# Last sums and norms of a decoder layer on other engines, mask read from PSUM, a new order

### Which function is being tuned?

```python
# x: 64 x 128 x 128, ctx: 64 x 120 x 128, mask: 64 x 120, all float32
def attn(x):                          # a linear recurrence over the sequence
    h = einsum('btd,ed->bte', x, w_in) + b_in
    state = sigmoid(a) * state + b * h_t          # for every t
    return einsum('btd,ed->bte', states, w_out) + b_out
def xattn(x):                         # attention to a masked context
    s = einsum('bph,bqh->bpq', x, ctx)
    p = softmax(s * m) * m;  alpha = p / (sum(p) + 1e-13)
    return relu(einsum('bph,oh->bpo', alpha @ ctx, map_W) + map_b)
def ffn(x):                           # 75% of the 128 tokens go through a block
    top = top_k(einsum('bld,d->bl', x, w_router), 96)
    return x with rows top replaced by gelu(x[top] @ w_block)
x = x + attn(layernorm(x))
x = x + xattn(layernorm(x))
x = x + ffn(layernorm(x))
```

### What does the change do?

The relu and the sum with the stream of groups 13 to 17 become one operation on VectorE (sum_here). The third norm of groups 12 and 13 goes to GpSimd (two passes of its own), that of groups 15 to 17 to VectorE (norm_here); group 14 stays on ScalarE. For groups 15 to 17 ScalarE copies the router's column alone and takes the Gelu straight from PSUM; their separate Gelu goes. The predicated copy reads its mask from PSUM, and the second ranking has a bank of its own. The last chunk of four sequences is cut into two of two. The first loads, the first steps of each engine and the steps behind the loop are put in a new order; in the loop the same steps follow each other in a rotated list.

```diff
 EARLY = 13
-CHUNKS = [(0, 8), (8, 16), (16, 24), (24, 32), (32, 40), (40, 48), (48, 52), (52, 56), (56, 60), (60, 64)]
+CHUNKS = [(0, 8), (8, 16), (16, 24), (24, 32), (32, 40), (40, 48), (48, 52), (52, 56), (56, 60), (60, 62), (62, 64)]
 EARLY_CHUNKS = 6
-SUM_HERE = 18
-NORM_HERE = 18
+DIRECT = 15
+SUM_VECTOR = (13, 14, 15, 16, 17,)
+NORM_VECTOR = (15, 16, 17,)
+NORM_POOL = (12, 13,)
 EPS = 1e-5
 TINY = 1e-13
...
 
+        def wait_gelu(eng, c):
+
+            if groups_to(c) > DIRECT:
+                wait_group(eng, gate_ready, groups_to(c) - 1)
+            else:
+                eng.wait_ge(gelu_ready, c + 1)
+
         def add_stream(eng, ops, c):
 
             if c < EARLY_CHUNKS:
                 eng.wait_ge(picked, c + 1)
             else:
-                eng.wait_ge(gelu_ready, c + 1)
+                wait_gelu(eng, c)
             ops.tensor_tensor(result(c), result(c), stream(c), ALU.add).then_inc((finished if c < EARLY_CHUNKS else summed)[c], 1)
...
             load_tokens(0)
+            load_mask()
             load_tokens(1)
+            load_tokens(2)
             load_bias()
-            load_mask()
-            load_tokens(2)
+            load_context(0)
+            store_mask()
             load_tokens(3)
-            load_map()
-            store_mask()
-            load_context(2)
-            load_context(1)
-            load_context(0)
+            load_tokens(4)
             load_mask_rows(0)
             load_mask_rows(1)
-            load_tokens(4)
+            load_context(1)
+            load_map()
...
             def sum_x2(g):
-                if not has(g) or g >= SUM_HERE:
-                    return
-                wait_group(pool, att_clipped, g)
+                if not has(g) or g in SUM_VECTOR:
+                    return
+                pool.wait_ge(att_clipped, 1 + sum(n not in SUM_VECTOR for n in range(g)))
                 nc.gpsimd.tensor_tensor(rows(xs, g), slot(att, g), rows(xs, g), ALU.add).then_inc(x2_ready, 1)
 
             def keep(g):
                 wait_group(pool, xn3_turned, g)
-                nc.gpsimd.tensor_tensor(rows(xn3, g), rows(xs, g), rows(xn3, g), ALU.add).then_inc(kept_ready, 1)
+                nc.gpsimd.tensor_tensor(rows(xn3, g), rows(xs, g), rows(xn3, g), ALU.add).then_inc(kept_ready[g], 1)
+
+            def norm_pool(g):
+                if g + TRAIL < NG:
+                    wait_root(pool, rstd_ready, g, LN3)
+                else:
+                    pool.wait_ge(late_roots, g + TRAIL - NG + 1)
+                step = 2 * NORM_POOL.index(g)
+                mean = stat(bn, g, LN3)[:, :, 1].unsqueeze(2).broadcast_to([P, size(g), D])
+                nc.gpsimd.tensor_tensor(rows(xn3, g), rows(xs, g), mean, ALU.subtract).then_inc(xn3_pool, 1)
+                pool.wait_ge(xn3_pool, step + 1)
+                nc.gpsimd.tensor_tensor(rows(xn3, g), rows(xn3, g), stat(rstd, g, LN3).unsqueeze(2).broadcast_to([P, size(g), D]),
+                                        ALU.mult).then_inc(xn3_pool, 1)
...
+            centre2(15)
             mask_context(17)
-            centre2(15)
-            sum_x2(13)
             centre2(16)
+            norm_pool(12)
             add_bias(17)
-            sum_x2(14)
+            norm_pool(13)
             centre2(17)
             keep(13)
-            sum_x2(15)
-            sum_x2(16)
             late_root(18)
             late_root(19)
-            sum_x2(17)
             keep(14)
+            late_root(20)
             pool_add(1)
-            late_root(20)
             pool_add(3)
+            pool_add(5)
             keep(15)
             keep(16)
-            pool_add(5)
             keep(17)
...
-                nc.scalar.activation(rows(gate, g), wide[:, 0:size(g), 0:D + 1], ACT.Copy).then_inc(gate_ready, 1)
+                if g < DIRECT:
+                    nc.scalar.activation(rows(gate, g), wide[:, 0:size(g), 0:D + 1], ACT.Copy).then_inc(gate_ready, 1)
+                else:
+                    nc.scalar.activation(rows(gate, g)[:, :, D], wide[:, 0:size(g), D], ACT.Copy)
+                    nc.scalar.activation(rows(gate, g)[:, :, 0:D], wide[:, 0:size(g), 0:D], ACT.Gelu_apprx_tanh).then_inc(gate_ready, 1)
...
             def norm3(g):
-                if not has(g) or g >= NORM_HERE:
+                if not has(g):
                     return
...
             def clip_attended(g):
-                if not has(g) or g >= SUM_HERE:
+                if not has(g) or g in SUM_VECTOR:
                     return
...
+            norm3(14)
+            copy_x1(17)
+            copy_probs(16)
+            exponentials(17)
             copy_mapped(17)
-            guess(17)
-            copy_probs(16)
-            copy_x1(17)
             copy_x2(13)
-            clip_attended(15)
-            norm3(14)
-            exponentials(17)
-            clip_attended(16)
+            copy_probs(17)
             load_gelu()
-            copy_probs(17)
             gelu(0)
+            gelu(1)
             copy_x2(14)
-            gelu(1)
-            clip_attended(17)
             gelu(2)
             copy_gate(13)
-            norm3(15)
-            copy_gate(14)
             gelu(3)
             copy_x2(15)
+            copy_gate(14)
             gelu(4)
-            norm3(16)
+            gelu(5)
             copy_gate(15)
-            norm3(17)
+            gelu(6)
             copy_x2(16)
-            gelu(5)
+            gelu(7)
+            copy_gate(16)
             copy_x2(17)
-            copy_gate(16)
-            gelu(6)
             copy_gate(17)
-            gelu(7)
-            gelu(8)
-            gelu(9)
...
+            def keep_here(g):
+                wait_group(dve, xn3_turned, g)
+                nc.vector.tensor_tensor(rows(xn3, g), rows(xs, g), rows(xn3, g), ALU.add).then_inc(kept_ready[g], 1)
+
+            def select(c):
+
+                (lo, hi), part = CHUNKS[c], int(c >= EARLY_CHUNKS)
                 dve.wait_ge(dropped_turned, part + 1)
-                nc.vector.tensor_copy(droppedT[:, lo:hi], rank_ps[:, 2 * part + 1, 0:hi - lo]).then_inc(drop_ready, 1)
-
-            def select(c):
-
-                lo, hi = CHUNKS[c]
                 if c < EARLY_CHUNKS:
-                    dve.wait_ge(gelu_ready, c + 1)
-                    dve.wait_ge(drop_ready, 1)
+                    wait_gelu(dve, c)
                 else:
                     dve.wait_ge(summed[c], 1)
-                    dve.wait_ge(drop_ready, 2)
-                    dve.wait_ge(kept_ready, groups_to(c) - EARLY)
-                chosen = droppedT[:, lo:hi].bitcast(mybir.dt.uint32).unsqueeze(2).broadcast_to([P, hi - lo, D])
+                    for g in range(START.index(lo), groups_to(c)):
+                        dve.wait_ge(kept_ready[g], 1)
+                first = START[PARTS[part][0]]
+                chosen = rank_banks[part][:, 1, lo - first:hi - first].bitcast(mybir.dt.uint32).unsqueeze(2).broadcast_to([P, hi - lo, D])
                 nc.vector.copy_predicated(result(c), chosen, xn3[:, lo:hi]).then_inc(picked if c < EARLY_CHUNKS else finished[c], 1)
...
+            sum_here(13)
             stats2(16)
-            scale_attended(13)
             newton(15)
+            stats3(13)
             maximum(15)
+            scan(17)
             invert(14)
             scale_attended(14)
-            stats3(13)
-            scan(17)
             newton(16)
+            sum_here(14)
             sum_x1(17)
+            stats3(14)
             stats2(17)
             maximum(16)
             gather(0)
-            stats3(14)
+            newton(17)
             invert(15)
             rank(0, 0, 1)
             scale_attended(15)
             rank(0, 1, 2)
-            newton(17)
+            sum_here(15)
             rank(0, 2, 3)
+            maximum(17)
+            rank(0, 3, 4)
+            stats3(15)
+            rank(0, 4, 5)
             invert(16)
-            rank(0, 3, 4)
-            maximum(17)
-            rank(0, 4, 5)
+            rank(0, 5, 6)
             scale_attended(16)
-            rank(0, 5, 6)
-            stats3(15)
-            rank(0, 6, 8)
+            rank(0, 6, 7)
+            sum_here(16)
+            late_shift(18)
+            rank(0, 7, 8)
+            invert(17)
+            rank(0, 8, 9)
+            scale_attended(17)
             stats3(16)
-            rank(0, 8, 9)
-            late_shift(18)
-            invert(17)
-            pick_rows(0)
-            scale_attended(17)
+            sum_here(17)
+            norm_here(15)
             select(0)
+            stats3(17)
+            select(1)
             late_shift(19)
-            select(1)
-            stats3(17)
+            vector_add(0)
+            late_shift(20)
+            norm_here(16)
             select(2)
-            vector_add(0)
             select(3)
-            late_shift(20)
+            norm_here(17)
+            vector_add(6)
             select(4)
-            vector_add(2)
-            vector_add(4)
```

(214 more changed lines are left out.)

14 lines of the change are left out of this document (2 added, 12 removed).

### What did one profiled run look like?

The page is one execution under the profiler, slowest core; times in us unless marked ns, Lnnn a source line. Parts: engine busy times, 40 slices in busy tenths (PEclk is TensorE's granted clock), DMA queues, the critical chain, the costliest instruction groups (busy, mean ns, idle before and its releaser), DMA issues. The chain is left out here.

```text
span 167.8 us, 3221 instructions
## 1 busy us (share of the span) xinstructions
PE 131.4 (78%) x940; PEld 115.6 (69%) x940; DVE 145.8 (87%) x392; ACT 126.1 (75%) x311; POOL 116.7 (70%) x118
## 2 busy tenths in 40 slices
PE   1077999798998999999999999999998468605100
PEld 1056678688888898898988989898896357504000
DVE  3487899999999999999999999997879969999990
ACT  3322356487999999999999999999999996846100
POOL 4239679699499696796967869667434569995700
PEclk9999999999999999999999999999999655555555
DMA  3667857474526434142120210000000000070896
GB/s 99 166 178 190 217 173 217 160 226 137 183 74 142 122 99 128 27 143 73 50 91 30 59 40 23 2 0 2 0 4 0 0 0 0 29 223 4 260 285 205
DMA packets 17855, 17.03 MB, mean 102 GB/s; under 512 B 1967, under 2 KB 16047, under 8 KB 17839
## 3 DMA queue, kind: packets, MB, share of 16 engines
q1 hardware_dynamic: 17263, 16.77, 34.3%
q10 hardware_dynamic: 576, 0.07, 0.3%
HBM read 12.52 MB, written 4.32 MB: 100 GB/s over the span
## 5 line engine op out<-in xcount | busy, mean ns | idle before, releaser
L846 DVE BATCH_NORM_STATS2 bn<-xs 128x6 f32<-128x256 f32 x96 | 35.6, 419 | 3.6 <-DMA xs<-in_x 3.2
L459 POOL TENSOR_TENSOR xs<-att,xs 128x512 f32<-128x512 f32 (+1 forms) x18 | 21.4, 1189 | 24.2 <-ACT att L637 24.2
L629 ACT ACTIVATE xn<-xs,shift,rstd 128x128 f32<-128x128 f32 x64 | 26.6, 498 | 3.5 <-DVE shift L813 2.5
L600 ACT ACTIVATE probs<-s_ps,negmax,rstd 128x120 f32<-128x120 f32 x64 | 23.9, 455 | 4.1 <-DVE negmax L890 4.0
L1172 PEld LDWEIGHTS wide<-block_in,xn3T 128*128 128x128 f32 x128 | 19.8, 226 | 9.5 <-issue 6.2
L1172 PE MATMUL wide<-block_in,xn3T 128*128 128x129 f32 x128 | 21.6, 318 | 3.4 <-ACT xn3T L616 1.4
L443 POOL TENSOR_TENSOR xs<-xs,bias 128x512 f32<-128x512 f32 (+1 forms) x18 | 20.7, 1154 | 1.7 <-DVE bias L786 1.7
L821 DVE TENSOR_TENSOR_SCAN yT<-decay_row,h_ps 128x512 f32<-128x512 f32 (+1 forms) x18 | 19.6, 1089 | 1.2 <-PE h_ps L1108 1.2
L423 POOL TENSOR_TENSOR xn<-xs,rstd 128x512 f32<-128x512 f32 (+1 forms) x18 | 17.0, 946 | 5.0 <-DVE rstd L806 4.9
L433 POOL TENSOR_TENSOR c_masked<-cT_in,mask_all 128x480 f32<-128x480 f32 (+1 forms) x18 | 19.8, 1098 | 1.0 <-DMA mask_all<-masks 1.0
L1118 PE MATMUL o_ps<-w_outT,yT 128*128 128x128 f32 x128 | 18.4, 286 | 2.1 <-DVE yT L821 2.1
(11 more groups left out here) (77 smaller groups left out, 274.9 us busy)
## 6 DMA issues: line engine op xcount, KB each, us to landing
xs<-in_x SPq DMA_DIRECT2D x14, 256.0 KB, 6.6
cT_in<-in_cT SPq DMA_DIRECT2D x14, 240.0 KB, 3.2
mask_all<-masks SPq DMA_DIRECT2D x14, 240.0 KB
out<-gate SPq DMA_DIRECT2D x6, 512.0 KB, 4.0
out<-gate SPq DMA_DIRECT2D x4, 256.0 KB, 3.5
xs<-in_x SPq DMA_DIRECT2D x4, 128.0 KB, 3.5
cT_in<-in_cT SPq DMA_DIRECT2D x4, 120.0 KB, 2.3
mask_all<-masks SPq DMA_DIRECT2D x4, 120.0 KB
```

Source lines behind the costliest of these rows:

```text
L459: nc.gpsimd.tensor_tensor(rows(xs, g), slot(att, g), rows(xs, g), ALU.add).then_inc(x2_ready, 1)
L600: last = nc.scalar.activation(probs[:, g % U, j], s_view[:, j], ACT.Exp, bias=negmax[:, g % V, j:j + 1], scale=stat(rstd, g, LN2)[:, j:j + 1])
L629: last = nc.scalar.activation(rows(xn3, g)[:, j], rows(xs, g)[:, j], ACT.Identity, bias=stat(shift, g, LN3)[:, j:j + 1], scale=stat(rstd, ...
L846: last = nc.vector.bn_stats(pair, rows(xs, g)[:, j:j + 2].rearrange("p j d -> p d j"))
```

### How long did it take before?

| | |
|---|---|
| time, median of 3 runs | 169.44 us (169.31 to 169.7) |
| profiled execution: time, span | 169.61 us, 167.8 us |
| busy: TensorE, VectorE, ScalarE, GpSimd | 131.4, 145.8, 126.1, 116.7 us |
| stores of 512 KB and 256 KB, issue to landing | 4.0 us, 3.5 us |

### What was predicted before the run?

From 120 us to the last select VectorE was taken to set the time. 169.4 + 4.5 - 3 - 2 - 1 = 167.9 us, and somewhat more gain from the new order: 167.4 us, range 164.5 to 170.3 us.

### Did it help?

New time over old: 0.987, so faster.

| | before | after |
|---|---|---|
| time, median | 169.38 us (4 runs) | 167.12 us (4 runs) |
| ratio | | 0.987, 95% interval 0.9832 to 0.9908 |
| profiled execution: time, span | 169.61, 167.8 us | 166.68, 164.5 us |
| first scores gathered (VectorE, 48 sequences) | 126.31 us | 124.30 us |
| last scores gathered | 155.48 us | 148.18 us |

The kernel became 2.26 us faster, by medians. The profiled execution of after was the fastest of its four, so its trace shows a little more than that (2.93 us). The table cuts the traces at two marks that both kernels have: up to the gather of the first scores 2.01 us are gained, from there to VectorE's last end 1.81 us (37.33 against 35.52 us), and the last store gives 0.52 us back.

The account below looks back on a forecast made before the run.

Parts of the forecast that it names:

- 3 + 2 + 0.5 - 4.5: Tail from 120 us: 3 us idle recovered, 2 us earlier last scores and lighter contention, 0.5 us new order, 4.5 us added work.
- The earlier mask load gives about 1 us: Front: GpSimd waits for the mask until 7.17 us before the first scaling; loading it earlier gives about 1 us.
- The last scores come some 4 us earlier; 2 us for this and lighter contention: Tail: last root ahead of GpSimd's stream adds, shift earlier and cheaper, last scores some 4 us earlier; counted as 2 us.
- Five sums at 2.8 us, eight norms at 2 us: Tail, work added to VectorE: five sums from GpSimd 2.8 us together, eight 128x128 norms from ScalarE about 2 us.
- 3 us of idle time are recoverable: From 120 us VectorE idles 4.34 us, much of it behind hops through ScalarE and GpSimd; 3 us taken as recoverable.
- ScalarE's relief lies off VectorE's queue: Tail: ScalarE's relief and the fused Gelu lie off VectorE's queue; no gain counted for them.
- The strongest way to the other side: Tail: idle time stays, 4.5 us of added work comes through; with small savings 171.4 us; chance of slower 0.25.

### Why was the prediction right?

The time was forecast at 167.4 us and came at 167.12 us, on the forecast side. That it came so close is partly luck: by the forecast's sum the front was to give 1.0 us and the tail 1.0 us (3 + 2 + 0.5 - 4.5), measured alone they gave 1.66 and 0.6 us, and several terms were mis-sized with errors that cancelled.

- **Main cause.** Two gains that add up. The new front alone (loads and first steps on all engines, old tail) took 167.68 us against 169.54 us, by the ratio of the runs 1.66 us less (1.3 to 2.1 us); the new tail alone (old front) took 168.85 us, 0.6 us less (0.1 to 1.0 us); both together 2.2 us less (1.6 to 2.8 us). About three quarters of the gain are the front.
- **"The earlier mask load gives about 1 us."** The size was short (1.66 us for the whole front) and the reason not enough. The mask's load moved alone made the kernel slower, 170.18 us: GpSimd's first scaling came earlier, but VectorE takes its list in order and stood 2.15 us before the statistics of the third group, whose tokens now landed later, with the second group's root behind them. With that root moved ahead of these statistics as well, the kernel took 168.57 us, 1.0 us less than the kernel before. So the larger part of what held the front was an operation that waits for a load, put ahead of one whose data were there; moving the root without the mask's load was not tried, and 0.7 us of the front stay open.
- **"The last scores come some 4 us earlier; 2 us for this and lighter contention."** They came 7.3 us earlier, 5.3 us of it beyond the front's 2.0 us, and the contention did not get lighter where it was expected to: the last shift took 2.14 us beside a stream add of GpSimd, as it had taken 2.13 us. The root ran ahead of that add, but its shift on VectorE did not. Contention got lighter at the predicated copies, which the forecast had not counted: beside a GpSimd operation one took 2.04 us before, and 1.32 us after, with its mask in PSUM.
- **"Five sums at 2.8 us, eight norms at 2 us."** The sums took 3.7 us (one of them 1.55 instead of 0.7 us beside GpSimd's norm), the norms 4.1 us, 2.44 us of it in the last two, beside a stream add. In all VectorE has about 3 us more to do over nearly the same work (59.13 against 56.10 us), and not the 7.8 us of these thirteen operations: from the first scores on the stream adds on it took 8.3 instead of 9.8 us, the predicated copies 10.3 instead of 11.2 us, and the copies of the mask are gone; the rest is small steps.
- **"3 us of idle time are recoverable."** In the stretch that the forecast used (from 120 us on in the kernel before) the size was good: of VectorE's 4.34 us of idle time 0.98 us were left. Over a longer one, from 100.50 us in the kernel before, 4.84 of 7.04 us went, and this carries the tail. The reason was half right. The waits were put down to the hops through ScalarE and GpSimd, but in the forecast's stretch VectorE waited 2.1 us for TensorE (1.3 us for scores, 0.8 us for attention products), 1.3 us for roots on GpSimd, and 0.3 us for a sum. In the kernel after, over the longer stretch, only 0.6 us of waits for another engine are listed. The new order closes these gaps, and it needs the sums on VectorE: with them back on ScalarE and GpSimd in this order, VectorE waited 3.9 us for them and the kernel took 172.21 us, about 5 us more. The clock of TensorE is a second candidate for a part: the wait of 0.8 us before 136.01 us in the kernel before ended with four attention products that took 1.20 us at the lower level of the granted clock (0.50 from 132 to 136 us), where four took 0.61 us in the kernel after. No run parts the two.
- **Left out of the sum.** The end after VectorE's last operation grew from 4.16 to 4.68 us in the span, and by another 0.4 us outside it, of which no run shows the cause. Inside the span the final chunk of four sequences is now stored in two parts, and the last four stores are issued one behind the other, as the timeline of the DMA queue in the kernel after shows; the last of them is issued at 161.2 us, 1.4 us after VectorE's last operation had ended.

```profile
157.97 3.72 SPq L360 DMA_DIRECT2D out<-gate  x4
```

- **"ScalarE's relief lies off VectorE's queue."** Right as far as it was tried. In the 25.81 us ahead of the first scores ScalarE was busy 25.35 us before and 23.28 us after, and the lead of the new kernel did not grow there: 2.25 us at a maximum in the loop (98.71 against 100.96 us), 2.01 us at the first scores. The norms of groups 15 to 17 back on ScalarE changed nothing that four runs show (166.98 us). The fused Gelu and the mask read from PSUM were not tried by themselves.

The strongest way to the other side, in which the idle time stays and the added work comes through, did not happen: 7.04 us of VectorE's idle time over the longer stretch became 2.20 us.

### What carries over to other kernels?

At the start of a pipeline look on each engine for the operation that waits for a load and has ready work behind it in the list; moving a load forward without moving that operation can cost time, because another load lands later. When the engine that sets the end is the only one without room, count its idle time and its work in the same stretch: taking over another engine's small steps pays as long as the waits that vanish are longer than the steps, and a step that only trades its own time for a wait can stay where it is. A new order and the place of an operation have to be tested together; here the new order with the five sums back on ScalarE and GpSimd took 172.21 us, 2.6 us more than the old kernel.

### What did the runs show of the hardware?

An operation of VectorE that runs beside a GpSimd operation can take the whole length of the latter, however small it is: the shift of two values a partition took 2.14 us beside an add of GpSimd, and 0.14 us a microsecond earlier without one. An add of 128x1024 took 1.21 us on VectorE when it began ahead of GpSimd's, which then took 3.14 us, and 3.22 us when GpSimd's 2.17 us began first. The rankings beside GpSimd's adds of 128x512 were not slowed: their maxima stayed at 0.28 us. By these rows the three stream adds given to GpSimd lost VectorE 2.14 - 0.14 = 2.0, 2.44 - 0.59 = 1.85 and 3.22 - 1.21 = 2.0 us, each more than the 1.21 us that the add takes on VectorE; a kernel without them was not tried.

The Trainium skill, page "SBUF — State Buffer", section "Who interferes with whom", says that a VectorE instruction with two inputs in SBUF contends with a GpSimd instruction that reads SBUF, and that whichever comes second is blocked fully. The trace agrees for the shift and the adds: 2.14 against 0.14 us, and 3.22 against 1.21 us.

A predicated copy and a GpSimd operation hold each other up in the kernel before, where its mask lies in SBUF, and not in the kernel after, where it reads the mask from PSUM. With the mask in SBUF a copy of 128x1024 took 2.04 us, against 1.31 us without a GpSimd operation beside it, and a GpSimd add of 128x512 that began with a copy took 2.37 instead of 1.27 us. With the mask in PSUM a copy and such an add side by side took 1.32 and 1.36 us. The place of the mask was not changed by itself. The two pairs, before and after:

```profile
140.26 2.04 DVE L930 COPY_PREDICATED gate<-droppedT,xn 128x1024 f32<-128x1024 uint32 x1
138.75 2.37 POOL L463 TENSOR_TENSOR xn<-xs,xn 128x512 f32<-128x512 f32 x1
```

```profile
133.79 1.32 DVE L937 COPY_PREDICATED gate<-h_ps,xn 128x1024 f32<-128x1024 uint32 x1
133.65 1.36 POOL L474 TENSOR_TENSOR xn<-xs,xn 128x512 f32<-128x512 f32 x1
```

A store of the sync engine's queue is not free to issue: one took 0.37 us at 155.8 us, when the queue was quiet, and 0.5 to 1.2 us each in the row of four at the end.

The granted clock of TensorE stayed at its upper level (1.00, 2.4 GHz) from 130 to 140 us in the kernel after, where the mean had been 0.58 before. Before, it fell to the lower level (0.50, 1.2 GHz) behind a pause of 1.59 us that ended at 132.00 us; after, behind one of 1.70 us that ended at 140.46 us. Eight products of the block took 1.16 instead of 2.09 us meanwhile. VectorE was busy 10.00 of 10.00 us there, so in the kernel after the faster products left no wait of VectorE to shorten.
